# Loads of x and weights ahead of the adjacency, and another cut of the second product, in a two-product graph kernel

### Which function is being tuned?

```
h = relu(layernorm(x))
u = par_u[0]*par_u[1] * (diag_u[:,None]*h[:nu] @ W_u) + h[:nu]     # i: the same with the items' parameters
e = concatenate([u, i])
s = adj @ (adj.T @ e)
out = (s - mean(s)) * rsqrt(var(s) + 1e-5) * gamma + beta + h       # per row
return x + out
```

### Which lines change?

All five chunks of `x` are issued before the first piece of `adj`. The weights are loaded once each, into the upper half of the tile, and ScalarE copies them to the lower half; `par` is loaded as one row and spread by a matmul with ones; `gamma` and `beta` are loaded later. The accumulator holds 20 slots of two tiles that lie four tiles apart, and the second product takes three chunks of 8 tiles in its first step (24 tiles, 384 columns per matmul) and two in its second (16 tiles, 256 columns). The second step comes at the end of the next panel, and the flip of that panel's `v` right behind it. The last panel's second product goes in parts of 16, 16 and 8 tiles, the last in 128 columns per matmul, and the last group is centered with one set of 256-column matmuls that hold the matrix with and without `gamma`.

```diff
-            load_x(0)
-            load_x(1)
-            for k in range(CHUNKS - 2):
-                load(0, k)
-                load_x(k + 2)
+            for c in range(CHUNKS):
+                load_x(c)
             for p in range(PANELS):
-                for k in range(CHUNKS - 2 if p == 0 else 0, GROUPS):
+                for k in range(GROUPS):
                     if p >= 2:
-                        sp.wait_ge(step_done, 2 * (p - 2) + (1 if k < 2 * WIDE // LOAD else 2))
+                        sp.wait_ge(step_done, 2 * (p - 2) + (1 if k < FIRST * CHUNK // LOAD else 2))
                     load(p, k)
...
             act.wait_ge(cleared, 1)
+            act.dma_start(w_two[0:D, 0, 0:D], W_u).then_inc(w_in, 16)
             act.dma_start(diag[:, 0:TU], diag_u.rearrange("(p t) -> p t", t=TU)).then_inc(diag_in, 16)
             act.dma_start(diag[:, TU:T], diag_i.rearrange("(p t) -> p t", t=TI)).then_inc(diag_in, 16)
-            for half in range(2):
-                act.dma_start(w_two[D * half:D * half + D, 1, D * half:D * half + D], W_i).then_inc(w_in, 16)
+            act.dma_start(w_two[0:D, 1, 0:D], W_i).then_inc(w_in, 16)
...
             square(0)
+            act.wait_ge(w_in, 2 * 16)
+            nc.scalar.copy(w_two[D:P, :, D:P], w_two[0:D, :, 0:D]).then_inc(w_copied, 1)
             for c in range(CHUNKS):
                 take_turned(c)
                 if c + 1 < CHUNKS:
                     square(c + 1)
+                if c == 0:
+                    act.wait_ge(par_spread, 1)
+                    nc.scalar.copy(par[:].rearrange("p k n -> p (k n)"), spare[:, 0:4]).then_inc(par_ready, 1)
...
             for p in range(1, PANELS):
-                turn(p, 0, WIDE_AT)
+                if p > 1:
+                    turn(p, 0, FIRST_AT)
                 take_h(p - 1, 0)
-                turn(p, WIDE_AT, NARROW_AT)
+                turn(p, FIRST_AT if p > 1 else 0, TAKE_AT)
                 take_h(p - 1, 1)
-                turn(p, NARROW_AT, PAIRS)
+                turn(p, TAKE_AT, PAIRS)
...
+            def add_h(p, first, end, banks, rounds):
+                count = end - first
+                for n in rounds:
+                    s = SHIFTS[n]
                     pe.wait_ge(v_ready, G * p + n + 1)
                     for jb in range(JB):
                         for g in range(G):
+                            j = G * jb + (g - s) % G
+                            blocks = work[SQ * g:SQ * g + SQ, p % 2, CHUNK * first:CHUNK * end, SQ * j:SQ * j + SQ]
                             for h in range(2):
                                 last = nc.tensor.matmul(
+                                    banks[g][D * h:D * h + D, 0:4 * count * SQ].rearrange("d (m k r) -> d m k r", m=count, r=SQ),
                                     v_rep[SQ * g:SQ * g + SQ, s, jb, :],
+                                    blocks.rearrange("q (m h k) r -> q h m k r", h=2, k=4)[:, h],
                                     start=n == 0 and jb == 0, stop=n == G - 1 and jb == JB - 1)
+                return last
+
+            def first_step(p):
+                at_least(pe, h_taken, G * 2 * p)
+                pe.wait_ge(pair_turned, PAIRS * p + 4 * FIRST)
+                add_h(p, 0, FIRST, h_sum, range(G)).then_inc(step_done, 1)
+
+            def second_step(p):
                 pe.wait_ge(h_taken, G * (2 * p + 1))
                 pe.wait_ge(pair_turned, PAIRS * (p + 1))
+                add_h(p, FIRST, CHUNKS, h_sum, range(G)).then_inc(step_done, 1)
...
+            flip_v(0)
             for p in range(1, PANELS):
-                add_pairs(p, 0, FLIP_AT)
-                flip_v(p - 1)
-                add_pairs(p, FLIP_AT, WIDE_AT)
-                wide_step(p - 1)
-                add_pairs(p, WIDE_AT, NARROW_AT)
-                narrow_step(p - 1)
-                add_pairs(p, NARROW_AT, PAIRS)
-            flip_v(PANELS - 1)
+                before = FIRST_AT if p > 1 else 0
+                add_pairs(p, 0, before)
+                first_step(p - 1)
+                add_pairs(p, before, PAIRS)
+                second_step(p - 1)
+                flip_v(p)
...
             pe.wait_ge(h_taken, G * LAST_STEP)
-            pe.wait_ge(pair_turned, PAIRS * PANELS)
-            pe.wait_ge(gamma_ready, 1)
-            add_part(h_sum, 0, range(4))
-            add_part(late, 1, range(1))
+            pe.wait_ge(pair_turned, PAIRS * last_p + 8)
+            add_h(last_p, 0, 2, h_sum, range(G)).then_inc(step_done, 1)
+            pe.wait_ge(pair_turned, PAIRS * last_p + 16)
+            add_h(last_p, 2, 4, late, range(1))
...
+            pe.wait_ge(gamma_ready, 1)
+            for half in range(2):
+                for k in range(2):
+                    last = nc.tensor.matmul(last_bank[half][:, 2 * P * k:2 * P * k + 2 * P],
+                                            h_acc[:, 16 + 2 * half + k].rearrange("p g r -> p (g r)"),
+                                            center[:].rearrange("p a c -> p (a c)"), start=True, stop=True)
+                last.then_inc(fin_centered, 1)
```

More of the change, by code:

```diff
@@ L32, in build @@
     JB = W // P
[L33 to L41, removed]
+    SLOTS = T // 2
+    SECOND = CHUNKS - FIRST
+    TAIL = CHUNKS - 1
+    assert 2 * D == P and TU * P == NU and TU % CHUNK == 0 and CHUNK == 2 * LOAD
+    FIRST_AT = 4
+    TAKE_AT = 19
     LAST_STEP = 2 * (PANELS - 1)
@@ L90, in build @@
         late = [v_sum[0], v_sum[1], v_flip, spare]
-        fin_bank = [h_sum[0], h_sum[1], late[0], late[1], late[2]]
-        fin_gamma_bank = late[3]
+        fin_bank = [h_sum[0], h_sum[1], late[0], late[1]]
+        last_bank = [late[2], late[3]]
         x_in = [sem(f"x_in{c}") for c in range(CHUNKS)]
@@ L343, in _ @@
                 fin_root(m + 1)
-            fin_squares(TAIL)
+            for half in range(2):
+                act.wait_ge(fin_centered, TAIL + half + 1)
+                nc.scalar.activation(fin_square[:, TAIL, :].rearrange("p (b k c) -> p b k c", b=2, c=P)[:, half],
+                                     last_bank[half][:].rearrange("p (k a c) -> p k a c", a=2, c=P)[:, :, 0],
+                                     ACT.Square).then_inc(fin_squared, 1)
             fin_root(TAIL)
@@ L377, in turn, with take_h @@
                     nc.vector.transpose(pair, pair).then_inc(pair_turned, 1)
-            def take_h(p, narrow):
-                step = 2 * p + narrow
+            def take_h(p, second):
+                step = 2 * p + second
                 dve.wait_ge(step_done, step + 1)
+                slots = slice(4 * FIRST, SLOTS) if second else slice(0, 4 * FIRST)
+                count = slots.stop - slots.start
                 for g in range(G):
-                    rows = h_acc[:, WIDE:WIDE + NARROW, g, :] if narrow else h_acc[:, 0:WIDE, g, :]
-                    count = NARROW if narrow else WIDE
+                    rows = h_acc[:, slots, g, :]
                     sums = h_sum[g][:, 0:count * SQ].rearrange("p (t r) -> p t r", r=SQ)
@@ L445, in fin_scale @@
                 dve.wait_ge(fin_rstd, m + 1)
+            def fin_scale(m):
+                fin_inverse(m)
                 nc.vector.tensor_tensor(fin_z[:, m, :].rearrange("p (a d) -> p a d", d=D),
-                                        rows[:].rearrange("p (a d) -> p a d", d=D), over_d(fin[:, 2, m, :]),
+                                        fin_bank[m][:].rearrange("p (a d) -> p a d", d=D), over_d(fin[:, 2, m, :]),
                                         ALU.mult).then_inc(fin_scaled, 1)
@@ L464, in _ @@
[L464 to L467, removed]
+            take_part(h_sum, 0, 0, 8)
+            fin_sum(0, 1)
+            fin_sum(1, 2)
+            fin_scale(0)
+            fin_scale(1)
+            take_part(late, 1, 8, 8)
+            fin_sum(2, 3)
+            fin_sum(3, 4)
@@ new lines, in _ @@
+            fin_scale(2)
+            take_part(h_sum, 2, 16, 4)
+            fin_scale(3)
+            fin_sum(TAIL, TAIL + 2)
+            fin_inverse(TAIL)
+            for half in range(2):
+                nc.vector.tensor_tensor(fin_z[:, TAIL, :].rearrange("p (b k h d) -> p b k h d", b=2, h=2, d=D)[:, half],
+                                        last_bank[half][:].rearrange("p (k a h d) -> p k a h d", a=2, h=2, d=D)[:, :, 1],
+                                        fin[:, 2, TAIL, 4 * half:4 * half + 4].rearrange("p (k h a) -> p k h a", h=2, a=1)
+                                        .to_broadcast([P, 2, 2, D]), ALU.mult).then_inc(fin_scaled, 1)
@@ L468, in _ @@
+            dve.wait_ge(fin_scaled, TAIL + 2)
+            rows = xr[:, chunk(TAIL), :].rearrange("p (h k) d -> p k h d", h=2)
+            nc.vector.tensor_tensor(rows, rows, fin_z[:, TAIL, :].rearrange("p (k h d) -> p k h d", h=2, d=D),
                                     ALU.add).then_inc(last_ready, 1)
@@ L533, in narrow_step @@
+            def second_step(p):
                 pe.wait_ge(h_taken, G * (2 * p + 1))
                 pe.wait_ge(pair_turned, PAIRS * (p + 1))
```

(77 more changed lines are left out.)

115 lines of the change are left out of this document (50 added, 65 removed).

### What did one profiled run look like?

How to read it: one execution, slowest core, us unless ns; L and a number is a source line. 1 busy time by engine, 2 the same in 40 slices (tenths; PEclk the granted TensorE clock), 3 DMA queues, 4 the chain that set the end, 5 groups by cost and what they waited for, 6 DMA issues and landing times.

```text
span 403.6 us, 12439 instructions
## 1 busy us (share of the span) xinstructions
PE 379.6 (94%) x5840; PEld 224.8 (56%) x5840; DVE 288.3 (71%) x332; ACT 58.9 (15%) x152; POOL 38.9 (10%) x48
## 2 busy tenths in 40 slices
PE   2499999999999999999999999999999999996994
PEld 1466446644654664465466446645644664564974
DVE  3598959963992897399279829936991994595353
ACT  2340400030040003003000300210040012004110
POOL 4268600000000000000000000000000000000054
PEclk9999999999999999999999999999999999998996
DMA  6999999993995799399569929965992997000012
GB/s 176 382 386 387 386 386 376 386 377 124 390 387 182 234 392 387 96 393 386 206 246 387 386 64 394 385 230 194 387 387 83 370 387 286 2 2 2 3 55 80
DMA packets 55604, 108.44 MB, mean 269 GB/s; under 512 B 2528, under 2 KB 3552, under 8 KB 55552
## 3 DMA queue, kind: packets, MB, share of 16 engines
q1 hardware_dynamic: 54816, 107.49, 73.2%
q0 software_dynamic: 128, 0.07, 0.3%
q10 hardware_dynamic: 608, 0.09, 0.1%
HBM read 106.32 MB, written 1.31 MB: 267 GB/s over the span
## 4 chain that ended last, share of the span: by engine, by line
PE 84%; DVE 11%; DMA 2%; ACTq 1%; ACT 0%; issue 0%; POOL 0%; DVEq 0%; POOLq 0%
PE v_sum L501 37%; PE h_sum L525 31%; DVE work L377 8%; PE h_sum L540 7%; DMA w_two<-L_gnn_W_i_dram 2%; PE h_sum L584 2%; PE v_sum L584 2%; PE h_sum L489 1%; DVE h_acc L390 1%; PE spare L636 1%; PE v_flip L509 1%; PE v_flip L631 0%; PE v_sum L609 0%; PE h_sum L609 0%; PE h_sum L599 0%
## 5 line engine op out<-in xcount | busy, mean ns | idle before, releaser
L377 DVE STREAM_TRANSPOSE work<-work 128x1024 f32<-128x1024 f32 x200 | 227.6, 1207 | 0.2 <-PE v_sum L501 0.2
L501 PE MATMUL v_sum<-work,e 128*64 128x256 f32 x1600 | 180.6, 382 | 0.8 <-DMA work<-adj_dram 0.7
L501 PEld LDWEIGHTS v_sum<-work,e 128*64 128x64 f32 x1600 | 112.2, 137 | 67.6 <-issue 13.0
L525 PE MATMUL h_sum<-work,v_rep 32*64 32x512 f32 x2304 | 125.9, 589 | 0.1
L525 PEld LDWEIGHTS h_sum<-work,v_rep 32*64 32x64 f32 x2304 | 50.3, 132 | 71.2 <-issue 70.7
L390 DVE TENSOR_TENSOR h_acc<-h_sum,h_acc 128x512 f32<-128x512 f32 (+1 forms) x64 | 31.2, 551 | 74.0 <-PE h_sum L525 74.0
L309 ACT COPY v_t<-v_sum 128x256 f32<-128x256 f32 x10 | 3.7, 372 | 278.0 <-PE v_sum L501 278.0
L263 POOL TENSOR_TENSOR work<-work,gamma 128x512 f32<-128x512 f32 x4 | 5.1, 1268 | 340.9 <-DVE work L446 340.9
L540 PE MATMUL h_sum<-work,v_rep 32*64 32x256 f32 x1152 | 33.4, 378 | 0.0
L540 PEld LDWEIGHTS h_sum<-work,v_rep 32*64 32x64 f32 x1152 | 25.7, 131 | 7.0 <-issue 3.5
L323 ACT COPY v_rep<-v_flip 32x256 f32<-32x256 f32 x80 | 29.0, 363 | 1.2
(11 more groups left out here) (78 smaller groups left out, 134.0 us busy)
## 6 DMA issues: line engine op xcount, KB each, us to landing
work<-adj_dram SPq DMA_DIRECT2D x100, 1024.0 KB, 14.3
xr<-x_dram SPq DMA_DIRECT2D x5, 256.0 KB, 11.9
out_dram<-xr SPq DMA_DIRECT2D x8, 128.0 KB, 2.1
out_dram<-xr SPq DMA_DIRECT2D x1, 256.0 KB, 2.0
w_two<-L_gnn_W_u_dram ACTq DMA_DIRECT2D x2, 16.0 KB, 6.4
w_two<-L_gnn_W_i_dram ACTq DMA_DIRECT2D x2, 16.0 KB, 9.5
gamma<-L_gnn_ln_gamma_dram POOLq DMA_DIRECT2D x1, 32.0 KB, 7.0
beta<-L_gnn_ln_beta_dram POOLq DMA_DIRECT2D x1, 32.0 KB, 8.7
```

The source lines that it names most:

```text
L377: nc.vector.transpose(pair, pair).then_inc(pair_turned, 1)
L501: last = nc.tensor.matmul(v_sum[p % 2][D * h:D * h + D, 0:W // 2], e[:, t, :], work[:, p % 2, t, W // 2 * h:W // 2 * h + W // 2], start=t ...
L525: last = nc.tensor.matmul(h_sum[g][D * h:D * h + D, 0:WIDE * SQ].rearrange("d (t r) -> d t r", r=SQ), v_rep[SQ * g:SQ * g + SQ, s, jb, :], ...
```

### How long did it take before?

| | |
|---|---|
| time, median of 3 runs | 405.74 us (403.89 to 407.53) |
| profiled execution: its time, its span | 405.37 us, 403.6 us |
| TensorE matmul busy | 379.6 us (94%) |
| VectorE busy | 288.3 us (71%) |
| ScalarE, GpSimd busy | 58.9 us (15%), 38.9 us (10%) |
| TensorE busy from 78 to 114 us | 36.00 of 36.00 us |
| DMA share from 42 to 78, 78 to 114 us | 1.05, 0.85 |
| TensorE granted clock from 360 to 375, 395 to 404 us | 0.89, 0.60 |
| W_i transfers: issue to landing, median of two | 9.5 us |
| adj transfers: issue to landing, median | 14.3 us |

### Did it help?

The kernel needs nearly the same time, 0.5% more.

The changed kernel takes 407.84 us (median of 20 runs, 405.17 to 410.02) against 405.53 us of the kernel before beside it: a ratio of 1.005, 95% interval 1.0032 to 1.0069. It is slower by half a per cent where -6 us were forecast. The profiled execution took 407.66 us, with a span of 405.3 us.

A forecast was written before the change was run, and what follows sets the result against it. TensorE, busy 379.6 of 403.6 us, was taken as the bound. Terms -0.5 (panels), -2.0 (head), -2.5, -1.0, +1.5 and -1.5 (tail) summed to -6 us: 399.7 us, 394.5 to 405.0 for 8 in 10.

The forecast's parts named there:

- columns set the price and the count is nearly free: Steady panels: matmul time follows columns, 0.43 us per record of 512, 0.21 to 0.22 us per record of 256.
- the nine panels: Steady panels 1 to 9: 0 to -2 us, say -0.5 us, with one flip between matmul blocks fewer per panel.
- the flip after panel 0: Behind the first panel: nothing covers this flip any more, so it gives back 0.5 us.
- The rival named in the prediction: Price per record or late loads, 0.5 to 1 us per panel, no head gain: about 409 us; slower by over 1%: 0.09.
- The head: Start to first panel: earlier x and fewer weight transfers cut the 7.3 us weight wait; 2.5 us earlier, net -2.0 us.
- The end: Last panel's first part onward: waits -2.5 us, clock -1.0 us, 128-column tiles +1.5 us, centering -1.5 us.
- The part itself: Last panel's first part: 8.85 us against about 7 us by the rhythm; perhaps 1 us comes back.
- the 128-column part: Last tiles of the last panel: weight loads may set the pace at 128 columns, +1.5 us.
- From the last centering to the end: End of the kernel: wider centering matmuls and no second set of them, -1.5 us.

### Why was the prediction wrong?

**The main cause.** The changed kernel gained 10 us at its two ends and lost 11.65 us in the middle, because TensorE's instructions came late there. They come in pieces: packets of 16 KB, 254 to 258 instructions each, on a DMA queue of their own (46 packets before, 55 after). Seven times TensorE stood still inside the second product of the changed kernel, and each time it went on 1.2 to 1.6 us after such a packet had landed. Beside full traffic (a DMA share of 1.05) the packets started every 6.2 to 6.5 us, at 43.56, 50.03 and 56.21 us. A piece is 128 matmul records with their weight loads. Where nothing holds TensorE up, 256 records take 13.99 us at 512 columns, 10.58 us at 384 and 7.16 us at 256, so a piece lasts 7.0, 5.3 and 3.6 us. The old step of 512 columns just fits, and records of 384 and 256 columns do not. The old step of 256 columns, 128 records, was one piece long and ran in 3.71 us at a DMA share of 1.05; the new one is two pieces long. Why a packet starts late is not in the trace: its own transfer took 1.1 us beside full traffic and 0.9 to 1.1 us beside little.

What shows it: with the adjacency's transfers cut to a quarter from panel 2 on, the changed kernel took 396.3 us and all second steps 7.16 us. With the traffic left and half as many matmuls of twice the columns in the second step, that step took 7.12 us everywhere and the kernel 401.1 us. A third kernel, with the new head, a new end and the old steps of 512 and 256 columns, took 394.1 us. With nearly all matmuls of its step of 512 columns cut in two (the halves going round the pieces of the array) it rose to 425.0 us, and with the adjacency cut to a quarter beside that it took 402.1 us; 6.9 of the 8.0 us that are left lie in the one step that ran beside a full load. So neither the count nor the traffic alone makes the loss.

**The step that failed** is "columns set the price and the count is nearly free", the term that put the nine panels at -0.5 us although the change adds 128 matmul records to each (two steps of 256 records where there were 256 and 128). Read from eight records of 512 and eight of 256 columns, it was right for TensorE itself: with the transfers cut a panel takes 35.54 us against 35.65 us before. But the 256-column rows come from the last panel, where no adjacency is loaded any more (a DMA share of 0.00 to 0.02), and the conclusion was used for panels where the share goes up to 1.05. That the instructions themselves have to arrive was left out. The nine panels, with the flip after panel 0, were put at 0.0 us and made +11.65 us. The nine second steps lost 8.7 us (73.18 us against nine times 7.16 us) and the first steps 4.6 us (99.83 us against nine times 10.58 us), of which 3.0 us beside panel 1's load; the rest of the stretch took 1.7 us less than before.

**The rival named in the prediction** was a price per record, or late loads of the adjacency, at 0.5 to 1 us a panel, with a head that gains nothing: about 409 us. That 407.84 us came out close to it is luck. The loss is no price of a record, as it goes with the traffic; TensorE waited for the adjacency only twice, 1.6 us in all and both in panel 0; and the head did gain.

**The head** was put at -2.0 us: the first panel 2.5 us earlier, and 0.5 us given back by the flip behind it. The first panel ended 3.85 us earlier; the flip behind it brought two waits, of 0.5 and 0.6 us. The mechanism was right in kind: the first product with the weights starts at 8.71 us and not at 14.77 us. Which part did it is open. With the old order of the loads, or with the four weight transfers, put back alone the kernel of 394.1 us took 394.6 and 394.1 us, so neither is needed while the other stays. The head alone, on the old kernel, made 401.1 us.

**The end** was put at -3.5 us and made -6.1 us. It falls into four pieces. The last panel's first part started 2.8 us sooner after the cut, against 2.5 us forecast: of 4.0 us of waits 1.2 us were left, although by the profile this wait is for ScalarE's spreading of `v` and not, as forecast, for the second step's sums. The part itself went from 8.85 to 7.17 us, 1.7 us against the 1 us put for it; this term was mis-sized from a granted clock of 0.89 over 15 us, where the part alone (369.20 to 378.05 us) ran at 0.81 before and at 1.00 after. That the wait makes this clock is shown by putting back the wait for all transposes alone: after 6.91 us of idle time the part took 9.58 us at a mean granted clock of 0.74. From there to the last centering the two kernels differ by 0.2 us, where +1.5 us was put for the 128-column part: it cost 0.5 us (4.5 us in two halves against 4.0 us), and the wait before the last centering fell by 0.7 us (1.66 to 0.98 us). From the last centering to the end it was 9.1 us before and 7.7 us after, -1.4 us against -1.5, but the near hit hides two larger numbers: the centering took 2.0 us (397.62 to 399.62) where two sets took 5.0 us (394.48 to 399.44), and what stands behind it took 1.5 us more (5.7 against 4.2 us).

### What carries over to other kernels?

Before cutting matmuls smaller, set the time in which TensorE uses up some 256 instructions (matmuls and weight loads both count) against the time in which a piece arrives beside the kernel's own traffic, here 6.2 to 6.5 us; a rate read where no transfers run need not hold where they do. Keep the widest matmuls for the stretches in which the DMA engines are full and put short bursts, of one piece, elsewhere: with steps of 512 and 256 columns, the same head and an end as long (31.3 against 31.1 us from the last panel's first part on) the kernel took 394.1 us where steps of 384 and 256 took 407.8 us. TensorE's busy share is 94% in both kernels and says nothing of this; a stall between records shows only as "issue" inside one line's group.

### What did the runs show of the hardware that was not expected?

- TensorE went on 1.2 to 1.6 us after the end of an instruction packet in all seven pauses of the changed kernel (for instance at 78.33 us, where the packet ended at 76.93 us). The Trainium skill, in "Runtime: NRT & Kernel Launch", section "Instruction fetch mechanics", says that instructions are streamed in blocks of 16 KiB, 256 instructions, and calls the cost of crossing a block "mostly hidden". The size agrees with the 254 to 258 instructions per packet here; the hiding does not hold beside the adjacency's traffic, where one step took 13.54 us and not 10.58 us, and the measurement decides.
- The granted clock fell behind idle times of 1.91 us (0.83 over the next 10.09 us), 2.76 us (0.74 over 6.46 us), 3.49 us (0.81 over 8.85 us) and 6.91 us (0.74 over 10 us). It stayed at 1.00 behind 1.17 us (over 7.17 us) and 1.55 us (over 8.28 us).
- Two matmuls one behind the other on the same 32x64 piece of the array cost 16.18 us a step where the same matmuls going round eight pieces took 14.06 us.
- With six more changes a panel between matmuls of the first product (128x64 pieces of the array) and of the second (32x64 pieces), a panel took 1.0 us more, 0.17 us for one, if it is the changes that cost it.
